# A software-pipelined two-stage cross-attention kernel: TensorE's products regrouped, the queries' eviction on VectorE in every period

**Trace summary.** One profiled execution on the slowest core, in us unless ns is written; L12 is line 12 of the kernel. 1 busy time (PEld: TensorE's weight loads), 2 busy tenths in 40 slices (PEclk: granted clock), 3 DMA queues, 4 the chain that ended last, 5 costly groups with the idle time before them and its releaser, 6 DMA issues.

```text
span 2723.6 us, 72142 instructions
## 1 busy us (share of the span) xinstructions
PE 2660.0 (98%) x21760; PEld 2289.1 (84%) x21760; DVE 2244.0 (82%) x8287; ACT 2082.9 (76%) x7745; POOL 1095.3 (40%) x1540
## 2 busy tenths in 40 slices
PE   7999999999999999999999999999999999999998
PEld 6888888888888888888888888888888888888876
DVE  6888787888888887888788888878887888787877
ACT  4777777777777777777777777777777777777776
POOL 3343434343343434343434444344434343434332
PEclk9999999999999999999999999999999999999999
DMA  3010100000000101000100001010100000000000
GB/s 97 8 32 1 33 6 28 16 18 16 18 26 8 32 1 32 6 28 6 28 16 18 26 8 31 3 32 2 32 6 28 16 18 23 11 20 14 13 2 17
DMA packets 62527, 52.73 MB, mean 19 GB/s; under 512 B 20450, under 2 KB 62114, under 8 KB 62116
## 3 DMA queue, kind: packets, MB, share of 16 engines
q1 hardware_dynamic: 62116, 47.69, 5.9%
HBM read 30.89 MB, written 16.78 MB: 18 GB/s over the span
## 4 chain that ended last, share of the span: by engine, by line
PE 50%; ACT 26%; DVE 11%; issue 9%; POOL 3%; DMA 0%; ACTq 0%; DVEq 0%; SPq 0%; POOLq 0%
ACT prob L851 9%; PE ps L530 8%; PE ps L532 7%; PE ps L531 7%; PE ps L675 6%; PE ps L709 6%; PE ps L694 6%; PE ps L716 3%; DVE res L1082 3%; ACT prob_t L860 3%; PE ps L598 3%; DVE ff L1125 2%; ACT kt_raw L829 2%; ACT ln_t L866 2%; POOL enc_t_a L937 1%
## 5 line engine op out<-in xcount | busy, mean ns | idle before, releaser
L851 ACT ACTIVATE prob<-ps,nmax 128x256 f32<-128x256 f32 (+1 forms) x1536 | 625.9, 427 | 61.4 <-DVE nmax L1047 61.4
L1047 DVE TENSOR_REDUCE nmax<-ps 128x2 f32<-128x512 f32 (+1 forms) x768 | 392.3, 559 | 15.3 <-issue 12.1
L694 PE MATMUL ps<-ident,prob 128*128 128x128 f32 (+1 forms) x2560 | 329.3, 278 | 7.8 <-ACT prob L851 4.5
L851 ACT ACTIVATION_READ_ACCUMULATOR prob<-ps,nmax 128x1 f32 x1536 | 322.5, 210 | 0.0
L694 PEld LDWEIGHTS ps<-ident,prob 128*128 128x128 f32 (+1 forms) x2560 | 281.3, 142 | 34.9 <-ACT prob L851 18.5
L879 ACT ACTIVATE ff<-ps,cols 128x256 f32<-128x256 f32 x384 | 179.1, 472 | 128.6 <-PE ps L532 122.7
L1053 DVE COPY prob_t<-ps 128x512 f32<-128x512 f32 (+1 forms) x384 | 217.5, 594 | 56.8 <-PE ps L694 56.4
L530 PE MATMUL ps<-ln_hi,w_hi 128*128 128x256 f32 x768 | 249.9, 325 | 2.4 <-DVE ln_lo L1120 2.4
L1125 DVE SCALAR_TENSOR_TENSOR ff<-ff 128x256 f32<-128x256 f32 x384 | 179.7, 500 | 68.8 <-ACT ff L879 66.8
L925 POOL TENSOR_TENSOR kt_c<-kt_raw,keep_row 128x256 f32<-128x256 f32 (+1 forms) x126 | 77.1, 632 | 350.5 <-ACT keep_row L836 350.5
L925 POOL TENSOR_TENSOR kt_a<-kt_raw,keep_row 128x256 f32<-128x256 f32 (+1 forms) x126 | 76.6, 629 | 345.3 <-ACT keep_row L836 345.3
(11 more groups left out here) (318 smaller groups left out, 9202.1 us busy)
## 6 DMA issues: line engine op xcount, KB each, us to landing
out_t<-final SPq DMA_DIRECT2D x64, 256.0 KB, 2.2
xt_a<-in_x_t SPq DMA_DIRECT2D x21, 256.0 KB
xt_b<-in_x_t SPq DMA_DIRECT2D x21, 256.0 KB
xt_c<-in_x_t SPq DMA_DIRECT2D x21, 256.0 KB
prob_t<-in_w_qkvf SPq DMA_DIRECT2D x6, 512.0 KB, 3.9
ct_a<-in_ctx_t SPq DMA_DIRECT2D x21, 77.0 KB
cn_a<-in_ctx_n SPq DMA_DIRECT2D x21, 77.0 KB
ct_b<-in_ctx_t SPq DMA_DIRECT2D x21, 77.0 KB
```

The costliest lines, as they stand in the source:

```text
L694: mm = pe.transpose(bank2(j)[0:n, b, s * P:(s + 1) * P], prob[:, s, j, t:t + n], ident[:])
L851: act.activation(prob[:, s, j, 0:n], bank2(2 * s + j // 2)[:, j % 2, 0:n], ACT.Exp, bias=nmax[:, s, j:j + 1], accum_out=p_sum[:, s, j:j + ...
L1047: dve.tensor_reduce(nmax[:, s, 2 * pair:2 * pair + 2], bank2(2 * s + pair)[:, :, 0:n], AX.X, ALU.max, negate=True).then_inc(max_rd, 1)
```

**Old kernel.**

| what | before |
|---|---|
| time, median of 3 runs (lowest to highest) | 2727.17 us (2726.74 to 2729.48) |
| the profiled execution, its time and its span | 2725.72 us, 2723.6 us |
| TensorE (PE) matmul busy | 2660.0 us, 98% |
| TensorE weight load (PEld) busy | 2289.1 us, 84% |
| VectorE (DVE) busy | 2244.0 us, 82% |
| ScalarE (ACT) busy | 2082.9 us, 76% |
| GpSimd (POOL) busy | 1095.3 us, 40% |
| granted TensorE clock | 0.998 |

**Task.**

```python
scores = einsum('bsd,btd->bst', x, ctx)
ti = einsum('bst,btd->bsd', softmax(scores), ctx)
x0 = tanh(concatenate([x, ti], -1) @ trans_W + trans_b) + x
q, k, v = x0, ctx, ctx
for i in range(3):
    Q, K, V = relu(q @ Wq[i] + bq[i]), relu(k @ Wk[i] + bk[i]), relu(v @ Wv[i] + bv[i])
    attn = softmax(where(key_mask == 0, NEG, Qh @ Kh.T / 8))     # per head
    out = (attn * query_mask) @ Vh + q
    enc = gamma[i] * (out - mean) / (std + 1e-8) + beta[i]
    enc = leaky_relu(enc @ Wff[i] + bff[i], 0.2) + enc
    q, k, v = enc, enc, enc
```

**Change tried.** On TensorE both value blocks of a unit with 256 keys come together ahead of its second scores; the keys are projected right after the queries; both halves of the feed-forward product come ahead of the transposes back of the mixed values, which are joined into one step. With 256 keys the transposes of the normalised rows come ahead of those of the probabilities. VectorE evicts the queries in all periods (ScalarE did it in those with 77 keys). With 77 keys the first maxima and exponentials come ahead of the statistics (`spread`). The blend, joined too, comes at the period's end in periods without a closing alignment, and the first statistics move from it to `spread`. The natural-layout transposes use bank 7 instead of 4, since keys now follow queries. Other steps change place as the diff shows.

```diff
@@ -168,10 +168,10 @@
 
 
         BANK_MIX = 2
-        BANK_NATURAL, BANK_K = 4, 4
+        BANK_K = 4
         BANK_Q, BANK_AL_SCORES = 5, 5
         BANK_V, BANK_ROW = 6, 6
-        BANK_ZT, BANK_AL_TURN = 7, 7
+        BANK_NATURAL, BANK_ZT, BANK_AL_TURN = 7, 7, 7
         BANK_FF = (7, 6)
         BANK_AL_X = 0
         AL_CW = slice(D, 2 * D)
@@ -326,9 +326,9 @@
                     step("scores_0", attend)
                     if few_keys:
 
-                        step("spread", feed)
                         step("maxes_0", attend)
                         step("exps_0", attend)
+                        step("spread", feed)
                         step("scores_1", attend)
                         step("maxes_1", attend)
                         step("values_0", attend)
@@ -337,73 +337,76 @@
                         step("center", feed)
                     else:
                         step("values_0", attend)
+                        step("values_1", attend)
                         step("maxes_0", attend)
                         step("spread", feed)
                         step("scores_1", attend)
                         step("exps_0", attend)
-                        step("values_1", attend)
                         step("maxes_1", attend)
                         step("center", feed)
-                        step("exps_1", attend)
                     step("natural", project)
                     step("align_taken", opened_at(k - 1))
                     step("queries", project)
+                    step("keys", project)
 
                 def late():
                     step("natural_out", project)
                     if few_keys:
-                        step("queries_out_act", project)
+                        step("keys_out", project)
                     else:
+                        step("exps_1", attend)
                         step("values_out", attend)
-                        if closing is None:
-                            step("align_split", opening)
-                        step("queries_out_dve", project)
+                        step("keep", project)
+                    step("queries_out", project)
                     if closing is not None:
                         step("centered", feed)
                     step("align_low", closing)
-                    step("turn_0", attend)
-                    step("turn_1", attend)
-                    step("turn_2", attend)
-                    step("turn_3", attend)
-                    step("keep", project)
+                    if few_keys:
+                        for j in range(HEADS):
+                            step(f"turn_{j}", attend)
+                        step("norm", feed)
+                        step("norm_out", feed)
+                        step("keep", project)
+                    else:
+                        step("norm", feed)
+                        step("norm_out", feed)
+                        for j in range(HEADS):
+                            step(f"turn_{j}", attend)
+                        step("keys_out", project)
+                    step("align_rest", closing)
+                    step("norm_parts", feed)
                     step("weights", attend)
-                    step("align_rest", closing)
-                    step("norm", feed)
-                    step("norm_out", feed)
-                    step("norm_parts", feed)
-                    step("keys", project)
                     step("row", project)
-                    step("keys_out", project)
                     step("row_out", project)
-                    if few_keys or closing is not None:
-                        step("align_split", opening)
+                    step("align_split", opening)
                     step("mix", attend)
                     step("mix_out", attend)
                     if closing is not None:
                         step("normed", feed)
-                    step("align_turn", closing)
-                    step("align_turn_out", closing)
-                    step("align_out_0", closing)
-                    step("back_0", attend)
-                    step("blend_0", attend)
-                    if closing is not None:
-                        step("back_1", attend)
-                        step("blend_1", attend)
-                    step("align_out_1", closing)
-                    if k < 3:
-                        step("align_add", closing)
-                    step("align_parts", opening)
-                    step("encode_first", coming)
-                    step("align_turned", closing)
+                        step("align_turn", closing)
+                        step("align_turn_out", closing)
+                        step("align_out_0", closing)
+                        step("back", attend)
+                        step("blend", attend)
+                        step("align_out_1", closing)
+                        if k < 3:
+                            step("align_add", closing)
+                        step("align_turned", closing)
+                    else:
+                        step("align_parts", opening)
+                        step("encode_first", coming)
                     step("feed_0", feed)
-                    if closing is None:
-                        step("back_1", attend)
-                        step("blend_1", attend)
                     if feed is not None:
                         step("row_taken", project)
                     step("feed_1", feed)
                     step("feed_out", feed)
+                    if closing is not None:
+                        step("align_parts", opening)
+                        step("encode_first", coming)
                     step("leak", feed)
+                    if closing is None:
+                        step("back", attend)
+                        step("blend", attend)
                     step("encode", feed)
                     step("align_scores", opening)
                     step("align_probs", opening)
@@ -599,7 +602,8 @@
 
             def natural(u):
 
-                pe.wait_ge(kraw_rd, u.n * DT)
+                if not isinstance(u.n, int) or u.n > 2:
+                    pe.wait_ge(u_rd, (u.n - 2) * DT)
                 if u.l == 0:
                     pe.wait_ge(x0_rd, u.b * DT + DT)
                 else:
@@ -623,7 +627,7 @@
 
             def keys(u):
 
-                pe.wait_ge(nat_rd, u.n + 1)
+                pe.wait_ge(kraw_rd, u.n * DT)
                 for m in range(DT):
                     if u.l == 0:
                         for k in range(DT):
@@ -710,17 +714,12 @@
                                            start=b == 0, stop=b == len(blocks) - 1)
                     mm.then_inc(av_mm, 1)
 
-            def back(u, m):
-                pe.wait_ge(att_rd, u.n * DT + (m + 1))
-                for s in range(ST):
-                    mm = pe.transpose(ps[:, BANK_MIX + m, s * P:(s + 1) * P], att_t[:, m, s * P:(s + 1) * P], ident[:])
-                mm.then_inc(back_mm, 1)
-
-            def back_0(u):
-                back(u, 0)
-
-            def back_1(u):
-                back(u, 1)
+            def back(u):
+                for m in range(DT):
+                    pe.wait_ge(att_rd, u.n * DT + (m + 1))
+                    for s in range(ST):
+                        mm = pe.transpose(ps[:, BANK_MIX + m, s * P:(s + 1) * P], att_t[:, m, s * P:(s + 1) * P], ident[:])
+                    mm.then_inc(back_mm, 1)
 
             def row_taken(u):
 
@@ -728,7 +727,10 @@
 
             def norm(u):
 
-                pe.wait_ge(u_rd, u.n * DT)
+                pe.wait_ge(nat_rd, u.n + 3 if not isinstance(u.n, int) else min(u.n + 3, batches * LAYERS))
+
+                if isinstance(u.n, int) and u.n + 3 > batches * LAYERS:
+                    pe.wait_ge(u_rd, u.n * DT)
                 for s in range(ST):
                     pe.wait_ge(z_rd, u.n * ST + (s + 1))
                     for m in range(DT):
...
@@ -814,12 +816,6 @@
                 for s in range(ST):
                     ins = act.activation(enc_n[u.c][:, s, :], bank2(BANK_NATURAL)[:, s, :], ACT.Copy, accum_out=enc_sum[u.c][:, s:s + 1])
                 ins.then_inc(nat_rd, 1)
-
-            def queries_out(u):
-                act.wait_ge(q_mm, u.n + 1)
-                for m in range(DT):
-                    ins = act.activation(qt[u.c][:, m, :], bank2(BANK_Q)[:, m, :], ACT.Relu, bias=col(COL_BQ, u.l, m))
-                ins.then_inc(q_rd, 1)
 
             def keys_out(u):
                 n = T_CTX if u.l == 0 else S
...
@@ -1072,26 +1068,21 @@
                 dve.tensor_tensor(rscale[:], rsum[:], keep_q[u.c][:].unsqueeze(2).broadcast_to([P, ST, HEADS]), ALU.mult
                                   ).then_inc(rscale_rd, 1)
 
-            def blend(u, m):
+            def blend(u):
                 dve.wait_ge(rscale_rd, u.n + 1)
-                dve.wait_ge(back_mm, u.n * DT + (m + 1))
-                for s in range(ST):
```

(35 more changed lines are left out.)

**Effect.** The edit cost 2.0% of the run time.

| what | before | after |
|---|---|---|
| time, median (lowest to highest) | 2726.95 us (2726.42 to 2729.48) | 2783.12 us (2780.48 to 2785.32) |
| span of the profiled execution | 2723.6 us | 2781.4 us |
| TensorE matmul busy | 2660.0 us, 98% | 2653.3 us, 95% |
| VectorE busy | 2244.0 us, 82% | 2357.7 us, 85% |
| ScalarE busy | 2082.9 us, 76% | 2062.6 us, 74% |

The change made the kernel slower, by a ratio of 1.0204 (95% interval 1.0186 to 1.0221), 56 us. TensorE's busy time fell by 7 us and the span rose by 58 us: the time went into waits, not into work.

What follows compares the result with a forecast made beforehand. TensorE was taken to set the end in the six of nine periods without alignment work, so its savings count as time: 2727 - 42 - 2 - 11 = 2672 us, range 2635 to 2718 us, chance of faster 0.83.

Steps and rivals of the forecast that it cites:

- it arrives almost exactly in time: VectorE's chain: the late 1.67 us blend, statistics and centring finish almost exactly when TensorE turns the normalised rows.
- The prediction's rival: Normalised rows' transposes or second scores behind the late blend wait 0.4 us in each of 192 periods: 2749 us; slower 0.12.
- nothing else was counted on TensorE between the turns and the mixing: TensorE's sequence: beyond savings of 42, 2 and 11 us, nothing else removed; no wait ahead of the mixing named.
- 0.33 us a period forecast: TensorE, periods without alignment: joined groups save three entries (0.08 us each) and one exit (0.09 us), 42 us over about 128.
- 11 us were counted for it: Alignment periods: the last alignment product's wait for ScalarE's align_pt, about 22 us in all, shrinks; half counted, 11 us.
- 13 us counted there: Periods with alignment: about 2 us from an entry saved where keys are split, plus 11 us of align_pt wait.

**Why the prediction was wrong.**

The prediction was 2672 us, faster by 55 us; the kernel came to 2783 us, slower by 56 us.

**The main cause of the measured slowdown is the blend moved behind the leak.** It puts 1.6 us into VectorE's chain from the feed-forward's output to the centred rows. With the transposes back and the blend alone put back early, the kernel took 2720.8 us, 62 us less than the change as made, and 6 us less than before it; with the blend shortened by 0.5 us in place (leaving out one factor of each pair of heads) it took 2737.4 us; with the late blend alone on the old kernel it took 2876.1 us, 149 us more. Most of it is lost at one place a round, where keys are short and VectorE's loop turns over: the trace after shows 1.39 us of waiting for the centred rows and then 0.68 us for the blended ones. The first two periods of a round took 2.5 us more than before in the mean of 20 rounds, 50 us in all; with the early blend they took 13.39 and 11.90 us for 15.14 and 12.81 us.

Two things share in this loss at the start of a round. VectorE idles 0.9 to 1.1 us where its loop turns over; at the four starts of a round where the loop doesn't turn it doesn't, and there the first period takes 13.9 to 14.1 us instead of 15.0 us. About 1.0 us a round is thus the gap's, which the late blend leaves no slack to cover. Without the gap the two periods took 26.9 us, for 25.3 us with the early blend, so about 1.6 us a round is the late blend's own.

**Step that failed first: "it arrives almost exactly in time".** The prediction said this of the centred rows, with the blend now ahead of them on VectorE: TensorE would hardly wait for them. It named this very chain, counted it for the full period, and there it was nearly right: shortening the blend by 0.5 us gained only 0.07 us in a full period. It then took the full period for all of them. The period at the start of a round gives the chain less cover (0.85 us of keys for 1.5 us) and has the gap of 1.05 us in VectorE's stream where its loop turns. Before the change that gap was there too (0.70 us in one turn), and it cost at most 0.3 us a round: the first period of a round took 13.3 us in the mean within the loop and 13.0 us outside of it. The prediction's rival, that the transposes of the normalised rows or the second scores wait 0.4 us in every period for 2749 us, named two waits that came, but once a round and of 1.39 and 0.68 us. That a wait of 0.4 us did come in 128 periods is chance: it was another one, ahead of the mixing, which the prediction didn't name.

**Second failed step: nothing else was counted on TensorE between the turns and the mixing.** Moving the keys ahead took 1.5 us of products, and moving the normalised rows ahead 0.35 us, out of the place where VectorE copies the third turned head. That copy takes 0.69 us and TensorE now arrives before it is done: 0.61 us from mask row to mixing for 0.22 us, and 41.8 us of waiting in 128 periods. It isn't VectorE's load, as VectorE was idle ahead of both copies in the kernel with the early blend. Two runs moved the wait by the order alone. With the late blend kept and the softmax turns put back ahead of the normalised rows, the step was 0.20 us and the kernel took 2758.1 us, 25 us less. In the kernel with the early blend, with only the turning order of the heads changed to 0, 2, 1, 3, the step fell to 0.32 us and the time from 2720.8 to 2698.2 us. With the early blend and the softmax turns put back the step was 0.20 us too, but the kernel took 2768.7 us, since ScalarE now evicted the mixed values later and TensorE waited 58.3 us for them. The wait ahead of the mixing is what hid the gain that the early blend left.

**Third: the saving itself was mis-sized, 0.33 us a period forecast and 0.06 us found.** The rows for a single entry were read rightly, but their neighbours pay back. Scores and values together took 3.97 us for 4.09: one entry of 0.1 us saved, and the exit of 0.09 us not saved, because the joined group still ends in scores, and the group that used to exit without cost into the transposes is the one that vanished. The stretch from natural layout to the last turn, in the kernel with the early blend, took 5.52 us for 5.46 us: queries with keys gained 0.07 us, the transposes around them lost it. The joined feed-forward halves took 1.49 us for 1.66 us, but the four transposes at their end held TensorE 0.53 us, for 0.19 and 0.14 us in two pairs: 2.02 us for 1.99 us, so this join gained nothing. In the kernel with the early blend the full period without its 0.39 us of waiting would be 13.97 - 0.39 = 13.58 us, for 13.64 before. No run got there: the shortest full period of all was 13.77 us, in the kernel of 2698.2 us, so what that kernel gained on the old one it gained in other periods.

The Trainium skill, "TensorEngine Tiling (Array Packing)", section "Key Properties", says that a change of tiling mode drains TensorE. The scores contract over 64 rows and the products around them over 128, and the trace shows 0.21 us instead of 0.12 us at the step into them, in the joined form as well; the step also changes the data type, and no run here separates the two.

**What was right, and too small.** The wait for align_pt in periods with alignment, 19.9 us before, is gone, where 11 us were counted for it. The periods with alignment, with the one behind them, became 1.9 us a round shorter, about 39 us in all, for 13 us counted there, and this is lost again elsewhere. The part that wasn't counted lies in good part in the turning of the probabilities of 77 keys: it took 1.19 us before, while ScalarE's exponentials were still running, and 0.87 us after, when they were done ahead of it. No run separates the moved eviction of the queries from the moved steps here.

**What stays open.** What makes the gap at VectorE's loop: it was gone at all turns in the kernel with the shorter blend, with the same loop and orders, and no run says why. The way from the kernel's first mask row to its second took 13.3 us for 7.8 us, in part a wait of 2.8 us for the context's split; with the late blend alone on the old kernel it stayed at 7.8 us, so another moved step does it, and none was tested. Nor does a run say why four transposes between the feed-forward and the scores cost 0.53 us.

**What to carry to other kernels.**

In a software-pipelined kernel whose busiest engine is at 98%, regrouping its work to save tenths at changes of kind takes away the cover of some other engine's copy: for each product that moves, look at what stood behind it, and compare the latency that it hid (here 0.69 us of copy) with the entry saved (0.08 us). Judge a helper engine's chain at the period with the least cover and at the loop's turn, not at the typical one. Where a wait for a copy appears, first try the order of production within the group: turning the head that the slower consumer needs one place earlier was worth 22.6 us. When a run undoes one part, look whether something else changed with it: the run with the shorter blend lost the gap at the loop's turn too, which was worth about as much as the shorter blend.

**What the runs showed of the hardware.**

VectorE's stream shows a gap at the turn of its loop, 1.05 us once and 0.91 us a round later, in which it waits for nothing that the profile shows, though the scores that it reads next were done by 1301.4 us and its own instruction before them by 1302.7 us, and it starts them at 1303.74 us:

```profile
1431.02 1.29 DVE L1043 TENSOR_REDUCE nmax<-ps 128x2 f32<-128x512 f32 x2 [0.91 <-issue]
```

The Trainium skill, "Runtime: NRT & Kernel Launch", section "Instruction fetch mechanics", says that a taken branch out of the fetched window makes the engine fetch its target before it goes on; the place of the gap agrees, since it stands at the turns of the loop and at no other start of a round, and no run here tests it; the kernel with the shorter blend has the same turns and no gap. What the gap costs hangs on the engine's slack: about 1.0 us a round in the changed kernel, at most 0.3 us in the kernel before, and nothing with the early blend, whose first period of a round took 13.4 us within the loop and outside of it.
